# A graph attention layer: another order on ScalarE, three store slots, moved gathers and zero fills, and a softmax by groups

**Profile.** How to read it: one execution, slowest core, us unless ns; L and a number is a source line. 1 busy time by engine, 2 the same in 40 slices (tenths; PEclk the granted TensorE clock), 3 DMA queues, 4 the chain that set the end, 5 groups by cost and what they waited for, 6 DMA issues and landing times.

```text
span 1304.0 us, 17977 instructions
## 1 busy us (share of the span) xinstructions
PE 667.4 (51%) x5076; PEld 644.4 (49%) x5076; DVE 1020.2 (78%) x3024; ACT 638.6 (49%) x2331; POOL 847.8 (65%) x820
## 2 busy tenths in 40 slices
PE   2447776676666676675348999999800000000000
PEld 1447665576665566675248999999800000000000
DVE  4777876867777777886867888888669999999657
ACT  4458887767667675455110000000047677777435
POOL 5777777274662776775106878878777677776760
PEclk9869998867778886666755555555555555555555
DMA  3456685666667656999912332323179999999655
GB/s 104 139 147 193 204 253 166 201 182 202 201 206 252 212 161 212 370 367 328 312 45 99 102 131 102 131 103 131 54 260 352 343 351 356 355 351 339 237 193 188
DMA packets 157076, 281.39 MB, mean 216 GB/s; under 512 B 33324, under 2 KB 90053, under 8 KB 156976
## 3 DMA queue, kind: packets, MB, share of 16 engines
q1 hardware_dynamic: 110194, 185.81, 43.4%
q10 hardware_dynamic: 20126, 67.03, 13.6%
q0 software_dynamic: 26656, 27.40, 7.8%
HBM read 188.05 MB, written 94.79 MB: 217 GB/s over the span
## 4 chain that ended last, share of the span: by engine, by line
PE 28%; POOL 23%; DVE 16%; issue 14%; ACT 13%; DMA 4%; ACTq 1%; SPq 0%; DVEq 0%; POOLq 0%
POOL out_dram L578 18%; ACT relu_row L824 13%; PE psC L800 6%; PE psH L800 6%; PE psT L781 6%; POOL rows L544 5%; PE psT L612 5%; DVE stats L990 4%; PE psH L623 2%; DMA out_dram<-rows,scatter_idx 2%; DVE h_row L1020 2%; PE psC L623 1%; ACTq L858 1%; DVE rows L1013 1%; DMA y_agg<-out_dram 1%
## 5 line engine op out<-in xcount | busy, mean ns | idle before, releaser
L578 POOL DMA_INDIRECT out_dram<-rows,scatter_idx x394 | 444.5, 1128 | 196.6 <-issue 131.0
L544 POOL DMA_INDIRECT rows<-in_x_dram,src_idx x394 | 379.2, 963 | 126.6 <-issue 119.8
L824 ACT ACTIVATE relu_row<-x_in,shift 128x64 f32<-128x64 f32 x784 | 193.2, 335 | 45.7 <-DVE var L996 41.1
L612 PE MATMUL psT<-ident,relu_row 128*128 128x128 f32 x589 | 115.3, 355 | 147.7 <-ACT relu_row L824 147.7
L612 PEld LDWEIGHTS psT<-ident,relu_row 128*128 128x128 f32 x589 | 90.2, 182 | 162.5 <-ACT relu_row L824 157.7
L901 ACT COPY carry_row<-psT 14x68 f32<-14x68 f32 (+1 forms) x29 | 5.9, 204 | 264.8 <-PE psT L788 264.8
L817 ACT COPY relu<-psT 128x896 f32<-128x896 f32 (+1 forms) x85 | 76.2, 897 | 101.2 <-PE psT L612 101.2
L623 PE MATMUL psH<-w_pair,relu 128*128 128x136 f32 (+1 forms) x674 | 114.5, 340 | 0.0
L623 PEld LDWEIGHTS psH<-w_pair,relu 128*128 128x128 f32 x674 | 111.8, 252 | 0.0
L623 PE MATMUL psC<-w_pair,relu 128*128 128x136 f32 (+1 forms) x672 | 108.7, 329 | 0.0
L623 PEld LDWEIGHTS psC<-w_pair,relu 128*128 128x128 f32 x672 | 106.3, 242 | 0.0
(11 more groups left out here) (200 smaller groups left out, 1372.9 us busy)
## 6 DMA issues: line engine op xcount, KB each, us to landing
hot<-step_dst ACTq DMA_DIRECT2D x58, 512.0 KB, 7.4
key_rows<-key_table SPq DMA_DIRECT2D x28, 896.0 KB, 4.5
x_in<-in_x_dram SPq DMA_DIRECT2D x55, 448.0 KB, 4.5
nodes_h<-h_row SPq DMA_DIRECT2D x55, 448.0 KB
out_dram<-zeros SPq DMA_DIRECT2D x55, 448.0 KB
y_h<-nodes_h SPq DMA_DIRECT2D x55, 448.0 KB, 6.4
y_agg<-out_dram SPq DMA_DIRECT2D x55, 448.0 KB, 7.2
y_x<-in_x_dram SPq DMA_DIRECT2D x55, 448.0 KB, 5.3
```

The costliest lines, as they stand in the source:

```text
L544: nc.gpsimd.indirect_dma_start(out=to, out_offset=None, in_=table, in_offset=bass.IndirectOffsetOnAxis(ap=index, axis=0)).then_inc(done, 16)
L578: nc.gpsimd.indirect_dma_start(out=out[:, :], out_offset=bass.IndirectOffsetOnAxis(ap=scatter_idx[:, j:j + 1], axis=0), in_=rows[:, j, 0:F ...
L612: last = nc.tensor.transpose(psT[:, m * P:(m + 1) * P], flat(relu_row[:, q % 2, 2 * m:2 * m + 2, :]), ident[:, :])
L824: last = nc.scalar.activation(relu_row[:, q % 2, j, :], unit_slot(q)[:, j, :], ACT.Relu, bias=shift[:, q % 4, j:j + 1], scale=2.0)
```

**Timings so far.**

| what | value |
|---|---|
| median of three runs | 1310.6 us |
| profiled execution | 1305.84 us, span 1304.0 us |
| busy share of the span | PE 51%, DVE 78%, ACT 49%, POOL 65% |
| 100 to 150 us, of 50 us | DVE 37.87, ACT 44.27, PE 37.41, DMA share 0.74, 222 GB/s |
| 350 to 400 us, of 50 us | DVE 36.91, ACT 33.08, PE 34.07, DMA share 0.63, 204 GB/s |
| 550 to 600 us, of 50 us | DVE 39.03, ACT 23.39, PE 32.47, POOL 38.42, DMA share 1.07, 361 GB/s |
| 750 to 800 us, of 50 us | DVE 41.78, PE 50.00, POOL 40.26, DMA share 0.36 |
| 1100 to 1200 us, of 100 us | DVE 98.51, ACT 71.54, POOL 72.99, DMA share 0.99 |

**Task.**

```python
h = maximum(layernorm(x), 0)                # x: 100000 x 64
h = h @ W_node                              # 4 heads of 16
attn = leaky_relu(a_src[src] + a_dst[dst] + edge_attr @ W_edge, 0.2)   # 50000 edges, dst sorted
attn_max = zeros((n, H)).at[dst].max(attn)
attn = exp(attn - attn_max[dst])
attn_sum = zeros((n, H)).at[dst].add(attn)
attn = attn / (attn_sum[dst] + 1e-8)
out = zeros((n, H, HD)).at[dst].add(h[src] * attn[:, :, None])
y = out + h
result = x + layernorm(y) * gamma + beta
```

**Patch.** It does the following. ACT rectifies unit q+2 before it copies the turned unit q+1; DVE measures unit q+3 before it scales unit q; h_row and a_row have three slots. The step gathers move to other chunks. The zero fill of the output is issued in three parts: one unit in every second node unit from u = 12 (23 units), then during the one-hot blocks, then 14 units after the last unit is scaled. The softmax goes group by group (arguments, exponents, weights turned and copied), mixed with the first chunks; ACT instead of DVE clears the first column of the weights; the maximum of the two scans is taken ahead of the wait for the turned peaks. Chunk 0 is split into one of 6 and one of 8 tiles. Some buffers change place.

```diff
-    X_SLOTS, LD_SLOTS, NODE_SLOTS, SAME_SLOTS, Y_SLOTS = 3, 5, 3, 3, 4
+    X_SLOTS, H_SLOTS, LD_SLOTS, NODE_SLOTS, SAME_SLOTS, Y_SLOTS = 3, 3, 5, 3, 3, 4
...
-    fetch_at = {6: [0], 9: [1], 11: [2], 14: [3], 17: [4], 21: [5, 6, 7], 24: [8], 26: [9]}
+    fetch_at = {5: [0], 8: [1], 12: [2], 16: [3], 20: [4], 23: [5, 6, 7], 25: [8], 27: [9]}
...
+    HEAD = [6, U - 6]
+    rest = NT - U
+    chunks = HEAD + [U] * (rest // U) + ([rest % U] if rest % U else [])
...
+                if u >= 12 and u % 2 == 0:
+                    clear_out(cleared)
+                    cleared += 1
...
-            for u in range(NU):
+            late = NU - 14
+            for u in range(cleared, late):
                 if u % 2 == 0:
-                    sp.wait_ge(block_done, min(BLOCKS, 40 + u * 34 // NU))
+                    sp.wait_ge(block_done, 36 + (u - cleared) * (BLOCKS - 40) // (late - cleared))
                 clear_out(u)
...
             load_keys(0)
             load_keys(1)
-            for c in range(SU):
+            for u in range(late, NU):
+                clear_out(u)
+            for c in range(NC):
...
+            turn_weights(0)
             take_tails(0)
             turn_carry(0)
-            for c in range(SU):
-                if c and c + 1 < SU:
+            turn_weights(1)
+            take_sums(0)
+            take_tails(1)
+            turn_weights(2)
+            turn_carry(1)
+            turn_weights(3)
+            for c in range(1, NC):
+                if c + 1 < NC:
                     take_tails(c + 1)
...
             relu_root(0)
+            relu_root(1)
             copy_turned(0)
-            relu_root(1)
             for q in range(UNITS):
-                if q + 1 < UNITS:
-                    copy_turned(q + 1)
+                if q + 2 < UNITS:
+                    relu_root(q + 2)
                 for n in loads.get(q, []):
                     for b in half_blocks(n):
                         load_local(b)
-                if q + 2 < UNITS:
-                    relu_root(q + 2)
+                if q + 1 < UNITS:
+                    copy_turned(q + 1)
...
+            exponents(0)
+            copy_weights(0)
+            exponents(1)
+            copy_carry(0)
+            copy_weights(1)
+            exponents(2)
+            copy_weights(2)
+            exponents(3)
+            copy_carry(1)
+            copy_weights(3)
+            for c in range(2, NC):
+                copy_carry(c)
...
-                scale(q)
                 if q + 3 < UNITS:
                     measure(q + 3)
+                scale(q)
...
+            V.memset(carry[0:G, 0:1], 0.0)
+            arguments(0)
+            match_keys(0)
             terms(0)
+            arguments(1)
             scan_tails(0)
             terms(1)
             match_keys(1)
-            for c in range(SU):
-                if 1 <= c and c + 2 < SU:
+            arguments(2)
+            divide(0)
+            arguments(3)
+            scan_tails(1)
+            terms(2)
+            match_keys(2)
+            for c in range(1, NC):
+                if c + 2 < NC:
                     terms(c + 2)
                     match_keys(c + 2)
-                if 1 <= c and c + 1 < SU:
+                if c + 1 < NC:
                     scan_tails(c + 1)
                 divide(c)
```

More of the change, by code:

```diff
@@ L74, in gnn_layer_kernel, with tiles @@
     ATTR_SLOTS, ATTR_AT = 3, 9
-    def tiles(c):
-        return min(U, NT - U * c)
+    HEAD = [6, U - 6]
+    rest = NT - U
+    chunks = HEAD + [U] * (rest // U) + ([rest % U] if rest % U else [])
+    chunk_at = [sum(chunks[:c]) for c in range(len(chunks))]
+    NC = len(chunks)
+    def tiles(s):
+        return min(U, NT - U * s)
     def blocks(t):
@@ L129, in gnn_layer_kernel @@
         relu = sb("relu", [P, 2, U * F], scope=units)
-        a_row = sb("a_row", [P, 2, U, H], scope=units)
+        a_row = sb("a_row", [P, H_SLOTS, U, H], scope=units)
         stats = sb("stats", [P, 2, U, 6], scope=units)
@@ L143, in gnn_layer_kernel @@
         x_in = sb("x_in", [P, X_SLOTS, U, F], scope=early)
-        h_row = sb("h_row", [P, 2, U, F], scope=early)
+        h_row = sb("h_row", [P, H_SLOTS, U, F], scope=early)
         a_step = sb("a_step", [P, NODE_SLOTS, P, H], scope=early)
@@ L152, in gnn_layer_kernel @@
         w_row = sb("w_row", [P, 2], scope=early)
[L153 to L158, removed]
+        starts_i = sb("starts_i", [NC, 1], i32, scope=early)
+        starts_f = sb("starts_f", [NC, 1], scope=early)
+        tops_i = sb("tops_i", [NC, NU], i32, scope=early)
+        tops_f = sb("tops_f", [NC, NU], scope=early)
+        begun = sb("begun", [NC, NU], scope=early)
+        ones = sb("ones", [NC, 1], scope=early)
         attrs = ExitStack()
@@ L262, in gnn_layer_kernel @@
         scaled = sem("scaled")
-        h_stored = [sem(f"h_stored{s}") for s in range(2)]
+        h_stored = [sem(f"h_stored{s}") for s in range(H_SLOTS)]
         zeroed = sem("zeroed")
@@ L363, in nodes_stored @@
         def nodes_stored(u, s):
-            last = u if u % 2 == s else u - 1
-            return 2 * landed(s, last, 2) + (16 if s == 0 else 0)
+            return 2 * landed(s, u, H_SLOTS) + (16 if s == 0 else 0)
         def attr_parts(i):
@@ L445, in clear_out @@
                     .then_inc(zeroed, 16)
-            quarters = 0
+            quarters = cleared = 0
             for u in range(NU + 2):
@@ L476, in _ @@
                         .then_inc(local_stored, 16)
-            for u in range(NU):
+            late = NU - 14
+            for u in range(cleared, late):
                 if u % 2 == 0:
-                    sp.wait_ge(block_done, min(BLOCKS, 40 + u * 34 // NU))
+                    sp.wait_ge(block_done, 36 + (u - cleared) * (BLOCKS - 40) // (late - cleared))
                 clear_out(u)
-            for s in range(2):
+            for s in range(H_SLOTS):
                 sp.wait_ge(h_stored[s], nodes_stored(NU - 1, s))
@@ L488, in load_keys @@
                     sp.wait_ge(same_ready, c - 1)
-                n = tiles(c) * P
+                n = chunks[c] * P
                 sp.dma_start(key_rows[:, c % 2].rearrange("p t q -> p (t q)")[:, 0:n],
-                             key_table[U * c:U * c + tiles(c), :].rearrange("t q -> (t q)").partition_broadcast(P))\
+                             key_table[chunk_at[c]:chunk_at[c] + chunks[c], :].rearrange("t q -> (t q)").partition_broadcast(P))\
                     .then_inc(keys_in[c % 2], 16)
@@ L496, in place_carry @@
                 sp.wait_ge(carry_copied, c + 1)
-                n = tiles(c)
-                sp.dma_start(rows[0:1, U * c:U * c + n, :].rearrange("o t g -> o (t g)"),
+                a, n = chunk_at[c], chunks[c]
+                sp.dma_start(rows[0:1, a:a + n, :].rearrange("o t g -> o (t g)"),
                              carry_row[0:n, c % 2, :]).then_inc(carry_back[c % 2], 16)
@@ L516, in _ @@
                         sp.wait_ge(need_ready, 1)
-                    chunks = sp.value_load(need[0:1, u:u + 1], min_val=1, max_val=SU)
-                    sp.wait_ge(chunks_out, chunks)
+                    needed = sp.value_load(need[0:1, u:u + 1], min_val=1, max_val=NC)
+                    sp.wait_ge(chunks_out, needed)
                     for part, dram, n in unit_rows(out, u, F):
@@ L556, in _ @@
                 for t in fetch_at.get(s, []):
-                    for k in range(2):
+                    for k in range(H_SLOTS):
                         pool.wait_ge(h_stored[k], nodes_stored(last_unit[t], k))
@@ L568, in chunk_out @@
             def chunk_out(c):
-                pool.wait_ge(scattered[c % 2], 16 * sum(tiles(b) for b in range(c % 2, c + 1, 2)))
+                pool.wait_ge(scattered[c % 2], 16 * sum(chunks[c % 2:c + 1:2]))
                 pool.sem_inc(chunks_out, 1)
             pool.wait_ge(zeroed, 16 * NU)
-            for c in range(SU):
+            for c in range(NC):
                 pool.wait_ge(divided, c + 1)
-                for t in range(tiles(c)):
-                    j = U * c + t
+                for t in range(chunks[c]):
+                    j = chunk_at[c] + t
                     nc.gpsimd.indirect_dma_start(
@@ L581, in _ @@
                         .then_inc(scattered[c % 2], 16)
-                    if c and t == min(4, tiles(c) - 1):
+                    if c and t == min(4, chunks[c] - 1):
                         chunk_out(c - 1)
-            chunk_out(SU - 1)
+            chunk_out(NC - 1)
         def unit_slot(q):
@@ L597, in banked @@
                 return [(slice(0, n), ps[:, 0:n * G].rearrange("p (j g) -> p j g", g=G)[:, :, first:end])]
-            return [(slice(UH * b, UH * (b + 1)), ps[:, BANK * b:BANK * b + UH * G].rearrange("p (j g) -> p j g", g=G)[:, :, first:end])
-                    for b in range(2)]
+            return [(slice(UH * b, m), ps[:, BANK * b:BANK * b + (m - UH * b) * G].rearrange("p (j g) -> p j g", g=G)[:, :, first:end])
```

(83 more changed lines are left out.)

32 lines of the change are left out of this document (18 added, 14 removed).

**Estimate beforehand.** GpSimd's 394 scatters were taken to set the last 600 us, so gains come by moving their start. Softmax 12, projection 25 and the stretch behind the last node unit 10 sum to 47 us: 1263 us, range 1236 to 1287.

**After the run.** Faster: a run takes 5.8% less time than it did.

| | before | after |
|---|---|---|
| median | 1309.6 us (1305.84 to 1315.26) | 1234.4 us (1230.96 to 1235.23) |
| ratio to before, 95% interval | | 0.9417 [0.9378, 0.9457] |
| span of the profiled execution | 1304.0 us | 1233.4 us |

What follows compares the result with a forecast made beforehand.

Steps and rivals of the forecast that it cites:

- the projection stretch, "25 us, not 80": Projection, up to 484 us: new order and third slot remove most of ACT's 80.0 and DVE's 63.8 us waits; counted 25 us.
- DVE's 63.8 us of waits ahead of h_row: Projection, up to 484 us: DVE's waits, read as the two store slots, mostly removed by new order and third slot.
- the moved step gathers: Behind the last node unit: 28 gathers done before the later wait; 9 us last-gather wait goes, less DMA traffic; 10 us.
- strongest way to the other side: Zero fills and faster units saturate DMA queues, moved gathers stall one-hot work, POOL's start stays: 1318 us; slower 0.03.
- the softmax: Between segment maxima and first division: one group and six tiles remain, first division near 671 from 689.8 us; net 12 us.
- the scatters set the end: Last 600 us: GpSimd's 394 scatters, 1.46 us each, start at chunk 0's division; the change pays by moving that start.
- The forecast wait for the second chunk: After the first six scatters (8.8 us): chunk 1 waits behind chunk 2's tails on TensorE, near 686; about 7 us lost.

**Why the prediction was wrong, and where it was right.**

The prediction was faster, 1263 us in a range of 1236 to 1287. The direction was right; the measured 1234.4 us (ratio 0.9417 [0.9378, 0.9457]) lies just below the range, and the gain of 75 us is 1.6 times the 47 forecast.

**The main cause.** The two new orders, on ScalarE and on VectorE together, make the gain. The kernel before with these alone, and nothing else of the change, took 1232.9 us, ratio 0.942 [0.9373, 0.9468], the time of the whole change. With both put back in the changed kernel it took 1288.5 us. They belong together. VectorE's old order scaled a unit, for which it waited on the projection, ahead of measuring a later one, for which it had all it needed; so the statistics, the rectifying, the turn, the projection and the scaling formed one closed round trip over three engines, which served two units. VectorE's new order lets it serve three, and was worth 35 us alone (1272.5). ScalarE's new order then takes ScalarE's wait for the turning by TensorE out of each unit's time (71.1 us of waiting, then 3.0), and gave 40 us more. On the trip that serves two units it does the opposite: alone it put the copy, which the projection waits for, behind one more rectifying, and the kernel took 1340.7 us, 34 slower than before, with 128.8 us of ScalarE's waiting for the statistics. In the changed kernel ScalarE's order is worth only 13 us (1247.7 to 1234.4); that the stalls for step gathers told of below hide the rest was not tested.

**The step that failed: the projection stretch, "25 us, not 80".** Up to the last node unit 50.8 us went, and 74.4 with the orders alone (487.2 to 412.8 us). The first reason is a cause misread. The prediction took DVE's 63.8 us of waits ahead of h_row, where it scales a unit into the buffer that is stored, for waits for a store slot. With three slots and the old orders they were 72.8 us, and with the new orders and two slots 9.5 us; putting two slots back in the changed kernel gave 1238.2 us, within 4 us. They were waits for the projection, that is, the round trip: each of the 26 ended 0.08 to 0.10 us behind the last matmul of its unit's projection. The Trainium skill, Perfetto Trace Analysis, Optimization Strategy, says that consistent bubbles can mean too few buffers for the next tile; here the runs show that they did not. The same section's other advice, to find what releases each gap and ask how that dependency could start sooner, fits: the trace agrees, with ACT's wait for the turned unit down from 80.0 to 3.2 us. The second reason is that measuring ahead of scaling, VectorE's part of the new order, had no term of its own in the sum. The third: work per unit (4.2 us on DVE and 4.6 on ACT) was set against the 5.33 us of a unit in the clean stretch alone. There the gain was bounded so, though ACT was full already at 4.81 us a unit, busy for 28.00 of 28 us; but from 250 to 350 us DVE had 70.95 us of work in 100, and with the orders alone 87.68. More was to be had where no engine was full.

**A term that came out on the wrong side: the moved step gathers.** The prediction counted them among the gains, 10 us for the stretch behind the last node unit. That stretch gave 6.9 us, and not by the way forecast: TensorE's one wait for a step gather there, 8.9 us at 590 us, was to go, and a wait of 9.63 us stood at 454 us instead. Over the whole kernel the move cost 17 us: with the gathers back at their old places among the gathers of source rows the changed kernel took 1217.6 us, ratio 0.9278 [0.9244, 0.9312]. The move made the stretch behind the last node unit 5.7 us shorter and the one ahead of it 24.8 us longer. GpSimd's waits of before at the step gathers (52.4 us for stored nodes, 29.7 us unnamed) vanished with the faster units whether the gathers moved or not (5.0 us for stored nodes at the old places). At the new places the fifth gather was issued only at 396.4 us and TensorE stood 28.98 us for it. The prediction had this stall only inside its strongest way to the other side, beside 1318 us, and not as a price within the likely case. Its reason, that a wait of before would still be there after, was false.

**What held: the softmax.** The prediction had the first division some 40 us behind the last gathered unit (671 on a clock where that unit ends at 631), down from 60, and 12 us net after a wait for the second chunk. From the last gathered unit to the first scatter it took 42.0 us, from 60.0 before. Take the changed kernel with the old gather places and the kernel before with the two orders alone: their last gathered units come at nearly the same time (553.9 and 553.2 us), and in the first, with the new softmax, the first scatter comes 17.4 us earlier and the last 11.1. These two differ in the zero fill and the third slot as well, so the 11.1 us are the softmax's by argument and not by a run of its own. That the scatters set the end held too: from the first to the last they took 576.0 us before and 581.2 after. The forecast wait for the second chunk was 3.19 us, not 7.

**The way to the other side opened only in part.** It had the DMA queues full, so that units come late, and a stall at the moved gathers. The stall came. The queues did not hold the units back: from 112 to 140 us the DMA share rose from 0.73 to 0.83 and units still came at 4.81 us; from 250 to 350 us it was 0.87 and DVE did 87.65 us of work, the same as with the orders alone at a share of 0.78 (87.68). The early zero fill was not undone by itself, so its own price is open; together with the slot, the softmax and the moved gathers it comes to nothing beside the new orders, since these alone give the whole change's time. The 17 us that the gathers cost and the 11 that the softmax saved show what cancels in that.

**What to carry to other kernels.**

Where several in-order engines each take turns at two units of work, write down which instruction waits for which and look for a closed round trip; issue ahead the step whose inputs are ready (here measure) before the one that waits (here scale). Move one engine's order with its partner's: half of such a change lost 34 us here where the whole gained 75. Read a fix against a wait only after the stronger fix is in, since it can remove the same wait and leave only its price, as the moved gathers did; and before an unnamed wait is put down to a slot, look in the timeline for the instruction of another engine that ends just before it does.

**What the runs showed of the hardware that was not expected.**

TensorE's granted clock was lower in the clean stretch too where ScalarE's order was new and VectorE's old, and that lengthens the same round trip. From 112 to 140 us it was busy 21.57 us before and 23.49 after, with a granted clock of 1.00 both times (2.4 GHz). With ScalarE's order alone it was busy 20.30 us on fewer instructions (147 in place of 187), with 0.82, that is, part of the time at 1.2 GHz; the changed kernel with VectorE's old order has the same 20.30 us and 0.82. The windows of the kernel with ScalarE's order alone (busy us and instructions of PE, PEld, DVE, ACT and POOL, then granted clock, DMA share and GB/s):

```profile
112.00:140.00 28.00, 20.30 (x147) 19.88 (x146) 17.43 (x109) 19.68 (x68) 21.00 (x23) 0.82 0.60 185
250.00:350.00 100.00, 64.44 (x528) 61.40 (x526) 70.29 (x361) 63.47 (x227) 40.91 (x43) 0.74 0.61 192
```

Seven turns take 0.96 us in one unit of that kernel (at 132.85 us, behind 3.49 us of idle time) and 1.72 us in another (at 119.12 us, behind 4.21 us). The projection of 16 matmuls behind the first of them takes 3.35 us, where in the same stretch of the kernel before it takes 2.00. One round trip there lasts 12.80 us for two units, against 10.65 before; by these rows, as an estimate, 1.35 of the 2.15 us more are the clock's (3.35 less 2.00) and the rest is the order's, mainly the copy of 0.88 us that now stands in the trip. So a good part of the 34 us may be the clock's; no run separates the two.

The same holds, the other way round, for the gain: from 100 to 410 us the granted clock was 0.84 before and 0.90 with both orders alone, and over the whole kernel the same 5076 matmuls took 667.4 and 628.4 us. How much of the 75 us came by way of the clock is open too; in the clean stretch, at 1.00 both times, the orders alone brought a unit from 5.33 to 4.81 us. The Trainium skill, Perfetto Trace Analysis, Matmul Optimizations, says that the engine scales its power with utilization and wants matmuls back to back; the granted clocks here agree in direction, 0.82 where it was busy 20.30 of 28 us and 1.00 where it was busy 21.57 and 23.49.
